# Softmax rows split into fp16 parts before the transposes instead of after them

### What is the reference?

```python
mask = |q_pos - kv_pos| < 32, or q_pos < 16, or kv_pos < 16
q, k, v = hidden @ Wq, hidden @ Wk, hidden @ Wv        # 16 heads of 128
attn = softmax(q @ k.T * 128**-0.5 + mask)             # fp32
out = (attn @ v) @ Wo
x = x + out(layernorm(x))
x = x + ffn(layernorm(x))                              # 256 -> 1024 -> 256, gelu
```

### Which lines change?

POOL's `norm` now writes the high fp16 part `ph[.., 0, ..]` of the normalised row; `plo`, new on DVE, computes the same product again from `pr` and subtracts the high part, which gives the low part. Both lie in SBUF, padded with zeros to 256 columns. TensorE transposes the two halves of each part, four fp16 transposes into one fp16 view of `tp`, and one ACT copy of 512 fp16 columns brings both parts to `pt`. The order on ACT and DVE within a step changes with it: ACT does `blockhi` ahead of the copy, and DVE does `least` and `plo` where it did the low part of `pt` and `least`.

```diff
--- before.py
+++ after.py
@@ -114,7 +114,8 @@
         vext = sb("vext", [P, 2, 2, ST, DH], F16)
         ot = sb("ot", [P, 2, NH, S], F16)
         ssc = sb("ssc", [P, 2, KEYS])
-        pr = sb("pr", [P, 2, 2 * P])
+        pr = sb("pr", [P, 2, KEYS])
+        ph = sb("ph", [P, 2, 2, 2 * P], F16)
         pt = sb("pt", [P, 2, 2, 2 * P], F16)
         mask = sb("mask", [P, 3, KEYS])
         identf = sb("identf", [P, P])
@@ -226,8 +227,8 @@
         s_rc = sem("s_rc")
         s_nm = sem("s_nm")
         s_tr = sem("s_tr")
-        s_hi = sem("s_hi")
-        s_lo = sem("s_lo")
+        s_plo = sem("s_plo")
+        s_pt = sem("s_pt")
         s_pv = sem("s_pv")
         s_ohi = sem("s_ohi")
         s_olo = sem("s_olo")
@@ -390,10 +391,12 @@
                     pool.wait_ge(s_wk, h * 6 + m * 2)
                     nc.gpsimd.tensor_tensor(lo, wsc[:, m, :], hi, ALU.subtract).then_inc(s_wlo, 1)
 
-            def norm(n, b):
+            def norm(n, b, wait=True):
 
                 pool.wait_ge(s_rc, n + 1)
-                nc.gpsimd.tensor_tensor(pr[:, b, 0:KEYS], pr[:, b, 0:KEYS], ri[:, b:b + 1].to_broadcast([P, KEYS]),
+                if wait:
+                    pool.wait_ge(s_tr, n - 1)
+                nc.gpsimd.tensor_tensor(ph[:, b, 0, 0:KEYS], pr[:, b, :], ri[:, b:b + 1].to_broadcast([P, KEYS]),
                                         ALU.mult).then_inc(s_nm, 1)
 
             def phase(p, a, splits):
@@ -441,8 +444,8 @@
             pool.wait_ge(s_wsp, 1)
             for i in range(9):
                 split(1, 1, wfirst[:, 1, :, :, :], 0, i)
-            norm(0, 0)
-            norm(1, 1)
+            norm(0, 0, wait=False)
+            norm(1, 1, wait=False)
             with pool.Fori(0, LAST) as p:
                 phase(p, 0, True)
                 phase(p, 1, True)
@@ -523,8 +526,8 @@
                 b = t % 2
                 act.wait_ge(s_tt, n + 1)
                 if wait:
-                    act.wait_ge(s_tr, n - 1)
-                nc.scalar.activation(pr[:, b, 0:KEYS], ssc[:, b, :], ACT.Exp, bias=mn[:, b:b + 1], scale=-1.0,
+                    act.wait_ge(s_plo, n + 1)
+                nc.scalar.activation(pr[:, b, :], ssc[:, b, :], ACT.Exp, bias=mn[:, b:b + 1], scale=-1.0,
                                      accum_out=rs[:, b:b + 1]).then_inc(s_ex, 1)
 
             def ohi(p, a, quad):
@@ -536,9 +539,6 @@
             def phase(p, a, beside, follows, split=None):
                 names = order(beside)
                 for s in range(ST):
-                    act.wait_ge(s_tr, unit(p, a, s) + 1)
-                    act.wait_ge(s_pv, unit(p, a, s) + 1)
-                    nc.scalar.activation(pt[:, s % 2, 0, :], tp[s % 2][:, 0:2 * P], ACT.Copy).then_inc(s_hi, 1)
                     if s == 0:
 
                         blockhi(blk(p, a, 0) - 1, 1, "Q1", a)
@@ -549,6 +549,10 @@
                             act.wait_ge(s_pv, unit(p, a, 0) + 2)
                         i = names.index(name)
                         blockhi(blk(p, a, i), i % 2 if beside[0] else 1, name, 1 - a, p)
+                    act.wait_ge(s_tr, unit(p, a, s) + 1)
+                    act.wait_ge(s_pv, unit(p, a, s) + 1)
+                    nc.scalar.activation(pt[:, s % 2, :, :].rearrange("p l k -> p (l k)"),
+                                         tp[s % 2][:, 0:2 * P].bitcast(F16), ACT.Copy).then_inc(s_pt, 1)
                     if s + 2 < ST or follows:
                         exp(*((p, a, s + 2) if s + 2 < ST else (p + a, 1 - a, s + 2 - ST)))
                     if a == 1 and s == 0:
@@ -587,7 +591,7 @@
             root(7, slice(ST // 2, ST))
 
             act.wait_ge(s_z, 1)
-            nc.scalar.activation(sd[:, 0:1], pr[:, 0, 0:1], ACT.Exp).then_inc(s_warm, 1)
+            nc.scalar.activation(sd[:, 0:1], ph[:, 0, 0, 0:1], ACT.Exp).then_inc(s_warm, 1)
             blockhi(0, 0, FIRST[0], 0)
             act.wait_ge(s_ln, 13)
             for t in range(ST // 2, ST):
@@ -650,13 +654,13 @@
             V = nc.vector
 
 
-            V.memset(rs[:, :], 1.0).then_inc(s_lo, 2)
+            V.memset(rs[:, :], 1.0).then_inc(s_plo, 2)
             V.memset(ri[:, :], 1.0).then_inc(s_pv, 2)
             V.memset(mn[:, :], 0.0).then_inc(s_olo, 2)
-            V.memset(gri[:, :], 1.0).then_inc(s_nm, 1)
+            V.memset(gri[:, :], 1.0).then_inc(s_pt, 2)
             V.memset(grs[:, :], 1.0).then_inc(s_ge, 1)
             V.memset(ones[:, :], 1.0).then_inc(s_sg, 1)
-            V.memset(pr[:, :, :], 0.0).then_inc(s_z, 1)
+            V.memset(ph[:, :, :, :], 0.0).then_inc(s_z, 1)
             V.memset(vext[:, 0, :, :, :], 0.0).then_inc(s_z, 1)
             V.memset(vext[:, 1, :, :, :], 0.0).then_inc(s_z, 1)
 
@@ -757,8 +761,16 @@
                 n = unit(p, a, t)
                 b = t % 2
                 dve.wait_ge(s_ex, n + 1)
-                dve.wait_ge(s_nm, n)
+                dve.wait_ge(s_plo, n + 1)
                 V.reciprocal(ri[:, b:b + 1], rs[:, b:b + 1]).then_inc(s_rc, 1)
+
+            def plo(p, a, t):
+
+                n = unit(p, a, t)
+                b = t % 2
+                dve.wait_ge(s_nm, n + 1)
+                V.scalar_tensor_tensor(ph[:, b, 1, 0:KEYS], pr[:, b, :], ri[:, b:b + 1], ph[:, b, 0, 0:KEYS],
+                                       ALU.mult, ALU.subtract).then_inc(s_plo, 1)
 
             def olo(p, a, quad):
                 dve.wait_ge(s_ohi, p * 4 + a * 2 + quad + 1)
@@ -819,18 +831,19 @@
                 for s in range(ST):
                     if s + 1 < ST or follows:
                         reciprocal(*((p, a, s + 1) if s + 1 < ST else (p + a, 1 - a, 0)))
-                    dve.wait_ge(s_hi, unit(p, a, s) + 1)
-                    if splits and a == 1 and s == 4:
-                        chain(0, p + 2, 1, tp[0][0:6, 2 * P:3 * P], None)
-                    if splits and a == 1 and s == 7:
-                        dve.wait_ge(s_wlo, (p * 2 + 3) * 3)
-                        chain(5, p + 2, 1, tp[1][:, 3 * P:3 * P + 12], None)
-                    V.tensor_tensor(pt[:, s % 2, 1, :], tp[s % 2][:, 0:2 * P], pt[:, s % 2, 0, :],
-                                    ALU.subtract).then_inc(s_lo, 1)
                     if a == 1 and s + 2 == ST and follows:
                         dve.wait_ge(s_sc, p + 2)
                     if s + 2 < ST or follows:
                         least(*((p, a, s + 2) if s + 2 < ST else (p + a, 1 - a, s + 2 - ST)))
+                    if s + 1 < ST or follows:
+                        plo(*((p, a, s + 1) if s + 1 < ST else (p + a, 1 - a, 0)))
+                    if splits and a == 1 and s == 4:
+                        dve.wait_ge(s_pt, unit(p, a, s) + 3)
+                        chain(0, p + 2, 1, tp[0][0:6, 2 * P:3 * P], None)
+                    if splits and a == 1 and s == 7:
+                        dve.wait_ge(s_wlo, (p * 2 + 3) * 3)
+                        dve.wait_ge(s_pt, unit(p, a, s) + 3)
+                        chain(5, p + 2, 1, tp[1][:, 3 * P:3 * P + 12], None)
                     if splits and a == 1 and s in (4, 5):
                         chain(1 if s == 4 else 3, p + 2, 1, None, None)
                     if s == 0:
@@ -875,6 +888,8 @@
                     if a == 0 and not splits and not final and s == 7:
                         V.tensor_reduce(gs[:, 4:5], b1c[:, :], AX.X, ALU.max, apply_absolute_value=True).then_inc(s_gs, 1)
                     if follows and a == 1 and not splits:
+                        if s in (3, 6):
+                            dve.wait_ge(s_pt, unit(p, a, s) + 3)
                         lastscales(s)
                     if final and a == 0 and s >= 1:
                         wolo(s - 1)
@@ -965,6 +980,7 @@
             reciprocal(0, 0, 0)
             for i in (1, 2, 3, 4):
                 chain(i, 1, 1, None, None)
+            plo(0, 0, 0)
             blocklo(None, None, 4, FIRST[4], 0, n=4)
             chain(5, 1, 1, oo[1][:, 0:12], None)
             chain(6, 1, 1, None, 2)
@@ -1123,8 +1139,8 @@
 
             def transposed(p, a, t, scales, lasts):
                 n = unit(p, a, t)
-                pe.wait_ge(s_nm, n + 2)
-                pe.wait_ge(s_lo, n + 1)
+                pe.wait_ge(s_plo, n + 3)
+                pe.wait_ge(s_pt, n + 1)
                 if scales and a == 1 and t == 4:
                     maxima(1, tp[0][0:6, 2 * P:3 * P], p * 2 + 6)
                 if scales and a == 1 and t == 7:
@@ -1135,8 +1151,11 @@
                 if lasts and t == 6:
                     pe.wait_ge(s_lm, 2)
                     mm(tp[0][:, 3 * P:3 * P + 2], ones[0:2, :], ld[:, :], start=True, stop=True).then_inc(s_wt, 1)
-                nc.tensor.transpose(tp[t % 2][:, 0:P], pr[:, t % 2, 0:P], identf[:, :])
-                nc.tensor.transpose(tp[t % 2][:, P:2 * P], pr[:, t % 2, P:2 * P], identf[:, :]).then_inc(s_tr, 1)
+                dst = tp[t % 2][:, 0:2 * P].bitcast(F16)
+                for i in range(4):
```

(5 more changed lines are left out.)

### Where does the old version spend its time?

The page is one execution under the profiler, slowest core; times in us unless marked ns, Lnnn a source line. Parts: engine busy times, 40 slices in busy tenths (PEclk is TensorE's granted clock), DMA queues, the critical chain, the costliest instruction groups (busy, mean ns, idle before and its releaser), DMA issues.

```text
span 411.5 us, 13256 instructions
## 1 busy us (share of the span) xinstructions
PE 368.3 (90%) x4541; PEld 281.0 (68%) x4541; DVE 303.6 (74%) x974; ACT 239.2 (58%) x623; POOL 182.5 (44%) x312
## 2 busy tenths in 40 slices
PE   0769989999998999899999989998998999998596
PEld 0346768667776867687677768676766988983366
DVE  7865868878877878687787778877887568818752
ACT  1454676676667666766766676677677620218250
POOL 3724453737363554537363645545387400305110
PEclk9998999999999999999999999999999999999899
DMA  8802130321223040303213130210101050000002
GB/s 242 231 15 54 22 88 19 88 51 54 62 62 88 0 105 18 88 20 85 63 42 76 47 88 0 69 21 12 30 9 25 12 195 2 2 0 2 0 26 78
DMA packets 39307, 22.53 MB, mean 55 GB/s; under 512 B 8176, under 2 KB 39024, under 8 KB 39280
## 3 DMA queue, kind: packets, MB, share of 16 engines
q1 hardware_dynamic: 38464, 21.77, 19.6%
q10 hardware_dynamic: 816, 0.39, 0.3%
HBM read 16.39 MB, written 1.05 MB: 42 GB/s over the span
## 4 chain that ended last, share of the span: by engine, by line
issue 36%; POOL 26%; PE 21%; DVE 9%; ACT 4%; POOLq 1%; DMA 1%; DVEq 0%; ACTq 0%
POOL pr L396 8%; POOL wsp L391 6%; POOL wsc L386 6%; POOL wsp L388 6%; PE ss L1231 5%; PE pj L1231 4%; PE oo L1384 3%; PE pj L1097 2%; DVE ot L1049 1%; PE oo L1162 1%; DMA x_sb<-_attn_hidden_states_dram 1%; DVE tq L986 1%; PE ss L1121 1%; DVE bn L664 1%; PE tp L1085 1%
## 5 line engine op out<-in xcount | busy, mean ns | idle before, releaser
L396 POOL TENSOR_TENSOR pr<-pr,ri 128x208 f32<-128x208 f32 x128 | 68.3, 534 | 149.2 <-DVE ri L761 149.1
L527 ACT ACTIVATE pr<-ssc,mn 128x208 f32<-128x208 f32 x128 | 60.2, 470 | 80.4 <-DVE mn L752 80.4
L1097 PE MATMUL pj<-xT,wsp 128*128 128x512 f16 x384 | 97.0, 390 | 4.2 <-DVE q L742 2.7
L828 DVE TENSOR_TENSOR pt<-tp,pt 128x256 f16<-128x256 f32 x128 | 53.2, 416 | 39.8 <-ACT pt L541 37.2
L1121 PEld LDWEIGHTS ss<-k,q 128*128 128x128 f16 x1152 | 61.2, 98 | 1.5
L1121 PE MATMUL ss<-k,q 128*128 128x128 f16 (+2 forms) x1152 | 61.2, 194 | 0.0
L1097 PEld LDWEIGHTS pj<-xT,wsp 128*128 128x128 f16 x384 | 34.3, 99 | 38.6 <-issue 3.9
L541 ACT ACTIVATE pt<-tp 128x256 f16<-128x256 f32 x128 | 47.7, 372 | 16.7 <-PE tp L1139 16.7
L752 DVE CUSTOM_DVE_ANT_0 ssc<-ss,mask,sc 128x208 f32<-128x208 f32 x128 | 54.2, 424 | 0.0
L1104 PE MATMUL pj<-wsp,xT 128*128 128x128 f16 x768 | 48.2, 219 | 0.2 <-DVE q L742 0.2
L1138 PE MATMUL tp<-identf,pr 128*128 128x128 f32 x128 | 38.2, 299 | 8.9 <-POOL pr L396 8.9
(11 more groups left out here) (169 smaller groups left out, 660.2 us busy)
## 6 DMA issues: line engine op xcount, KB each, us to landing
wo_st<-in_L_attn_Wo_dram SPq DMA_DIRECT2D x1, 2048.0 KB, 10.7
vext<-v SPq DMA_DIRECT2D x32, 64.0 KB, 2.0
wst<-in_L_attn_Wk_dram SPq DMA_DIRECT2D x14, 128.0 KB, 2.3
wst<-in_L_attn_Wq_dram SPq DMA_DIRECT2D x14, 128.0 KB, 2.2
wst<-in_L_attn_Wv_dram SPq DMA_DIRECT2D x14, 128.0 KB, 2.3
vext<-v SPq DMA_DIRECT2D x32, 48.0 KB, 1.9
wmx<-in_L_attn_Wk_dram SPq DMA_DIRECT2D x12, 128.0 KB, 2.3
wmx<-in_L_attn_Wq_dram SPq DMA_DIRECT2D x12, 128.0 KB, 2.2
```

The costliest lines, as they stand in the source:

```text
L396: nc.gpsimd.tensor_tensor(pr[:, b, 0:KEYS], pr[:, b, 0:KEYS], ri[:, b:b + 1].to_broadcast([P, KEYS]), ALU.mult).then_inc(s_nm, 1)
L527: nc.scalar.activation(pr[:, b, 0:KEYS], ssc[:, b, :], ACT.Exp, bias=mn[:, b:b + 1], scale=-1.0, accum_out=rs[:, b:b + 1]).then_inc(s_ex, 1)
L828: V.tensor_tensor(pt[:, s % 2, 1, :], tp[s % 2][:, 0:2 * P], pt[:, s % 2, 0, :], ALU.subtract).then_inc(s_lo, 1)
L1097: last = mm(pj[:, bank, :], wsp[:, a, lw, m, c, :], xT[:, c, lx, i * 512:(i + 1) * 512], start=n == 0, stop=n == len(passes) - 1)
```

### What were the times without the change?

| | us |
|---|---|
| median of 3 runs | 411.81 (411.5 to 413.93) |
| the profiled execution's own time | 413.29 |
| its span | 411.5 |
| PE busy | 368.3 (90%) |
| PEld busy | 281.0 (68%) |
| DVE busy | 303.6 (74%) |
| ACT busy | 239.2 (58%) |
| POOL busy | 182.5 (44%) |

### Faster or slower?

The edit cost 6.0% of the run time.

The kernel became slower: 436.81 us median of 4 runs (435.81 to 437.94) against 411.71 us for the kernel before (4 runs), a ratio of 1.0598 with a 95% interval of 1.0547 to 1.0648, so about 25 us more. The profiled execution took 437.8 us, its span is 436.0 us.

What follows compares the result with a forecast made beforehand. TensorE was taken to set the pace; 411.8 + 9 for longer waits - 4 for faster fp16 weight loads and DVE no longer standing for ACT gave about 417 us, range 405 to 427.

Steps and rivals of the forecast that it cites:

- TensorE sets the pace and its own work hardly changes: Between 175 and 220 us TensorE is busy 42.66 of 45 us; four fp16 transposes take about 0.21 us, two fp32 0.22.
- The ACT copy at 591 instead of 372 ns: The 512-column fp16 copy adds 28 us of ACT work over 128 units, off TensorE's path since ACT has idle time.
- The subtraction at 0.43 us: DVE's subtraction ahead of the transposes, 208 columns, estimated at 0.43 us, no less DVE work than the 416 ns that go.
- The added path of about 0.5 us a unit: Subtraction and handover ahead of the transposes, mostly absorbed: 0.2 us for each of 47 waits, +9 us, less some 4.
- TensorE's waits for POOL's rows: TensorE already waits for POOL's rows 47 times, 24.4 us in all; each wait was counted 0.2 us longer.
- The rival: DVE's 37.2 us wait for ACT goes, POOL starts earlier, half of TensorE's 24.4 us go: about 401 us; faster 0.27.

### Why was the prediction wrong?

The forecast was 417 us, slower by 5 us; measured were 436.81 against 411.71 us, slower by 25. The direction held, the size did not, and the time lies outside the range of 405 to 427.

The main cause: the new DVE subtraction reads two tensors in SBUF, and while any POOL instruction that also works from SBUF is under way it stands still until that one ends. 79 of its 128 instructions met one. Their mean over all is 703 ns instead of 433, which is 35 us more of DVE time. With the same subtraction given one input in PSUM, and nothing moved, all 128 took 0.43 us and the kernel took 417.3 us against 414.46 (ratio 1.0074 instead of 1.0598): about 22 of the 25 us come from the blocking.

Step by step:

- TensorE sets the pace and its own work hardly changes (four fp16 transposes for two fp32 ones, forecast at 0.21 against 0.22 us). Right (0.48 us over nine passes is 53 ns each, not 54, and the 0.21 us stays): they took 0.23 us, and TensorE's busy time went from 368.3 to 371.3 us.
- The ACT copy at 591 instead of 372 ns, off TensorE's path. Right in both: it took 592 ns, and with the subtraction left out and this copy kept the kernel took 397.3 us, 17 us less than the kernel before took beside it (414.5 us).
- The subtraction at 0.43 us, "no less DVE work than the 416 ns that go". This step failed. 0.43 us is what it takes alone, but the duration of one instance was taken for all, and POOL's work beside it was put at nothing. The term was 128 x 0.43 = 55 us, and 90.0 us were measured.
- The added path of about 0.5 us a unit, +9 us less 4. For a subtraction that isn't blocked the net of +5 us is near: the run with one input in PSUM lost 0.74% (0.39 to 1.09), some 3 us. Some of that is luck, since the net is a small difference of larger terms: without any subtraction the kernel gained 17 us, and the unblocked subtraction put 20 back. And the added path was taken as the thing that costs. With the blocked subtraction kept and TensorE's wait for it taken away, the kernel still took 434.4 us (ratio 1.0515). What counted is that DVE was held, so that the work behind the subtraction in its queue came late: in that run TensorE's matmuls waited 25.1 us for DVE to read the projections out of PSUM (7.5 us in the kernel before), and only 5.6 us for POOL's product (9.1 before).
- TensorE's waits for POOL's rows, read as 47 waits and 24.4 us. This reading is too large as a measure of lost time. The view adds the waits of the matmuls and of the weight loads, and a weight load can wait while matmuls still run; only 8.9 us are the matmuls' own, and they were idle 17.3 us in all between 30 and 330 us (282.75 of 300 busy). The two entries in the kernel before:

```profile
PEld tp L1138 <- POOL pr L396: 15.5, 24, 1.6
...
PE tp L1138 <- POOL pr L396: 8.9, 23, 1.3
```

- The rival, that the reciprocals come earlier because DVE no longer stands for ACT (37.2 us before) and half of the 24.4 us go, with 401 us (the sum gives 399.6). Its first half came true: the wait of DVE for the ACT part of `pt` is gone. But DVE now stood 35 us inside the blocked subtraction, and waited 16.8 us for POOL's product and 23.0 us for the scores. With no subtraction at all the kernel does reach 397.3 us.

Why so many met a POOL instruction: the subtraction is released by POOL's product, and the next POOL instruction in the queue, a piece of the weight split, starts at that same moment. In the example at 222 us it begins 0.07 us ahead of the subtraction (222.17 against 222.24), in 59 of the 79 cases 0.07 or 0.08 us ahead, in the others up to 0.38 us; in all of them the subtraction ended 0.22 to 0.24 us behind it. It happens wherever POOL has a piece queued behind the product: in five steps of eight in each of 14 heads, with pieces of 0.61 to 0.67 us, and in nine steps near the end, with pieces of 1.47 to 1.64 us. That makes 14 x 5 + 9 = 79, the number counted in the trace. Between 310 and 336 us, among the long pieces, TensorE was busy only 17.32 of 26 us.

The kernel before showed it already. The same operation on two SBUF inputs makes the low part of some output weights there, seven times; L814 in its timeline:

```profile
302.51 0.62 DVE L814 SCALAR_TENSOR_TENSOR wo_sp<-wo_st,wos,wo_sp 128x256 f16<-128x256 f32 x1 [0.43 <-ACT wo_sp L575]
...
303.77 1.65 POOL L465 TENSOR_TENSOR wo_sp<-wsc,wo_sp 128x768 f16<-128x768 f32 x1
304.90 0.79 DVE L814 SCALAR_TENSOR_TENSOR wo_sp<-wo_st,wos,wo_sp 128x256 f16<-128x256 f32 x1 [0.20 <-ACT wo_sp L575]
```

It takes 0.47 or 0.48 us in four instances and 0.62, 0.62 and 0.79 us in three. The longest starts inside a POOL instruction that ends at 305.42 (303.77 + 1.65) and ends itself at 305.69, 0.27 us later; the two of 0.62 us end 0.28 us after the POOL instruction beside them. DVE's old low part of `pt`, with one input in PSUM, took 0.39 to 0.43 us in all 128 instances, 119 of them with POOL at work beside it. The forecast took its price from a row of one instance that lost next to nothing (484 ns), and not from the spread of this group.

What stays open: how the 20 us between the kernel with no subtraction and the one with an unblocked subtraction divide between the work on DVE and the place ahead of the transposes. A kernel with an unblocked subtraction off TensorE's path was not run.

### What carries over to other kernels?

Before work moves from PSUM to SBUF on DVE, look at what GpSimd does at that moment. An operation with two SBUF inputs, like the subtraction here, costs its own time (0.43 us) only if no GpSimd instruction that reads SBUF is under way; otherwise add what is left of that one, and remember that an instruction released by GpSimd can start just after GpSimd's next instruction, as 79 of 128 did here. Read the minimum and maximum of a group before its mean is used as a price, and where the maximum is far off, look at the other engines' rows at that time.

Taking a blocked instruction off its reader's path doesn't make it free, since it still holds the queue of its engine: letting TensorE go ahead without the subtraction gave back almost nothing (1.0515 against 1.0598).

### What did the runs show that was not expected?

- The subtraction is blocked fully and not slowed: it ended 0.22 to 0.24 us after the POOL instruction in 79 of 79 cases, whether that one took 0.61 or 1.64 us, with durations up to 1.80 us for an operation of 0.43 us.
- It works both ways, if the overlap is long enough. POOL pieces that came up 0.27 us before the end of a subtraction took 0.74 us instead of 0.61 (28 cases); those that came up 0.15 us before its end took 0.62 and 0.68 us instead of 0.61 and 0.67 (28 cases).
- The same DVE operation takes 434 ns with two SBUF inputs (undisturbed) and 433 ns with one in PSUM: the second SBUF input has no price of its own.
- The ACT copy of 512 fp16 columns out of PSUM took 592 ns, as much as 512 fp32 columns (591 ns in the kernel before), while 256 fp32 columns, as many bytes, took 372 ns: columns count here, not bytes.
